# Unrounded single-precision attend step on two column halves of TensorE

## The diff under test

The exponentials are no longer split: the attend step multiplies them as plain float32 with plain float32 values. The values' tiles are stored with 64 columns in place of 128; the transposing matmul now adds their high and low parts through an identity folded to 64 columns (`ident_2`). The two tiles of a block go to two halves of the array's columns: j = 0 writes PSUM partitions 0 to 63, j = 1 partitions 64 to 127 of the same bank, and the projection's doubled weights add the halves up as before. Energies and the attend step still alternate block by block, now 20 blocks apart. The ring has 23 places, which take over the room of `phi` and `plo` and the freed room of the values; x stays where it is and is not loaded again. The evacuations on VectorE are one plain loop, and the turned maxima are asked for two blocks later.

```diff
-IN_VALUES, IN_X, IN_PROB, IN_WEIGHTS = range(4)
+IN_VALUES, IN_LOW, IN_HALF, IN_PROB, IN_WEIGHTS = range(5)
...
+LOW_PLACES = 2
+HALVES_PLACES = 2 * XBUF
+PLACES = ([(IN_VALUES, s) for s in range(VALUES_PLACES)] + [(IN_LOW, s) for s in range(LOW_PLACES)]
+          + [(IN_HALF, s) for s in range(3)] + [(IN_PROB, s) for s in range(SLOTS)]
+          + [(IN_HALF, s) for s in range(3, HALVES_PLACES)] + [(IN_WEIGHTS, 0)])
 RING = len(PLACES)
-AHEAD = RING - 2
-E_AHEAD = AHEAD + 2
+E_AHEAD = RING - 3
...
-            for n in range(NC):
-                sp.wait_ge(*lo_done(last_block((IN_X, n))))
-                sp.dma_start(xs[:, n, :, :], x[:, n, :, :]).then_inc(x_again[n], 16)
...
-                        last = mm(ps[:, turn_bank(n), t * P:(t + 1) * P], vstack[:, n % 2, t * P:(t + 1) * P],
-                                  ident_r[:], start=True, stop=True)
+                        last = mm(ps[:, turn_bank(n), t * D0:(t + 1) * D0], vstack[:, n % 2, t * P:(t + 1) * P],
+                                  ident_2[:], start=True, stop=True)
...
             def attend0(i):
                 n, u = divmod(i, U0)
 
-                pe.wait_ge(*lo_done(i))
+                pe.wait_ge(s0_exp, i + 1)
                 for j in range(2):
-                    for part in (phi, plo):
-                        last = mm(ps[:, n % 2, :], v0[:, 2 * u + j, :],
-                                  part[:, i % SLOTS, j * BANK:(j + 1) * BANK],
-                                  start=u == 0 and j == 0 and part is phi,
-                                  stop=u == U0 - 1 and j == 1 and part is plo)
+                    last = mm(ps[j * D0:(j + 1) * D0, n % 2, :], v0[:, 2 * u + j, :],
+                              ring(i)[:, j * BANK:(j + 1) * BANK], start=u == 0, stop=u == U0 - 1)
                 last.then_inc(s0_av, 1)
...
             for i in range(BLOCKS):
-                if i + AHEAD < BLOCKS and (i + AHEAD) % U0 == U0 - 1:
-                    turn_max((i + AHEAD) // U0)
                 if i + E_AHEAD < BLOCKS:
                     energy0(i + E_AHEAD)
+                turned = i + E_AHEAD - TURN_MAX_BEHIND
+                if turned < BLOCKS and turned % U0 == U0 - 1:
+
+                    turn_max(turned // U0)
...
-                if hi_on(i) == ON_ACT:
-                    round0(i)
...
-                if lo_on_pool(i):
-
-                    pool.wait_ge(*lo_done(i - 1))
-                    pool.wait_ge(*hi_done(i))
-                    nc.gpsimd.tensor_tensor(plo[:, i % SLOTS, :], ring(i), phi[:, i % SLOTS, :].bitcast(F32),
-                                            ALU.subtract).then_inc(lo_pool, 1)
...
+            for i in range(E_AHEAD, BLOCKS):
+                evacuate0(i)
+                if i % U0 == 0 or i == BLOCKS - 1:
+
+                    negate_max(NC - 1 if i == BLOCKS - 1 else i // U0 - 1)
```

More of the change, by code:

```diff
@@ L49 @@
 SLOTS = 4
-IN_VALUES, IN_X, IN_PROB, IN_WEIGHTS = range(4)
+IN_VALUES, IN_LOW, IN_HALF, IN_PROB, IN_WEIGHTS = range(5)
 VALUES_PLACES = 8
-PLACES = ([(IN_VALUES, 0), (IN_VALUES, 1)] + [(IN_X, n) for n in range(NC)] + [(IN_PROB, s) for s in range(SLOTS)]
-          + [(IN_VALUES, s) for s in range(2, VALUES_PLACES)] + [(IN_WEIGHTS, 0)])
+LOW_PLACES = 2
[3 more added lines that the diff above has]
+          + [(IN_HALF, s) for s in range(3, HALVES_PLACES)] + [(IN_WEIGHTS, 0)])
 RING = len(PLACES)
-AHEAD = RING - 2
-E_AHEAD = AHEAD + 2
+E_AHEAD = RING - 3
 EBUF = 3
@@ L72 @@
 MOVE_AT = 4
-SHARES_AT = BLOCKS - AHEAD + 6
+SHARES_AT = BLOCKS - 12
+TURN_MAX_BEHIND = 2
 FOLD_AT = 2 * P
-WO_AT = {BLOCKS - 18: 0, BLOCKS - 13: 3, BLOCKS - 12: 4, BLOCKS - 8: 5, BLOCKS - 6: 6, BLOCKS - 4: 1, BLOCKS - 2: 2}
+WO_AT = {BLOCKS - 18: 0, BLOCKS - 14: 3, BLOCKS - 12: 4, BLOCKS - 8: 5, BLOCKS - 6: 6, BLOCKS - 4: 1, BLOCKS - 2: 2}
 WO_ORDER = list(WO_AT.values()) + [NC - 1]
@@ L83 @@
 X1_ON_POOL = [4, 5, 6]
-ON_ACT, ON_POOL, ON_DVE = range(3)
-LAST = BLOCKS - AHEAD
 LOWS_AT = {NC - 3: 1}
@@ L101 @@
 QK_HI, QK_LO, VALUES, TURN, ENERGY, LOW = range(6)
[L104 to L114, removed]
 def values_on_pool(n):
@@ L219, in build @@
         prob = sb("prob", [P, SLOTS, WIDE], F32)
+        with nc.sbuf_tensor("ring_halves", [P, HALVES_PLACES, WIDE], F32) as ring_halves:
+            pass
         phi = sb("phi", [P, SLOTS, WIDE], F32R)
@@ L254, in build @@
         ident_r = sb("ident_r", [P, P], F32R)
+        ident_2 = sb("ident_2", [P, D0], F32R)
         gbo = sb("gbo", [P, CT], F32)
@@ L283, in build @@
         z_dram = nc.dram_tensor("z_dram", (QC, P, TPC), F32, kind="Internal").ap()
+        with nc.sbuf_tensor("v0s", [P, N], F32) as v0s:
+            pass
         v_low = sb("v_low", [P, NT * C], F32R)
-        v0 = v_low[:, 0:NT * 2 * D0].rearrange("p (t m) -> p t m", t=NT)
+        v0 = v0s[:, 0:NT * D0].rearrange("p (t m) -> p t m", t=NT)
+        ring_low = v0s[:, NT * D0:N].rearrange("p (s n) -> p s n", s=LOW_PLACES)
         k0lo = v_low[:, N:2 * N]
@@ L309, in ring @@
                 return ring_values[:, index, :]
-            if kind == IN_X:
-                return xs[:, index, :, :].rearrange("p k n -> p (k n)")
+            if kind == IN_LOW:
+                return ring_low[:, index, :]
+            if kind == IN_HALF:
+                return ring_halves[:, (index % 2) * XBUF + index // 2, :]
             return prob[:, index, :] if kind == IN_PROB else ring_weights[:, :]
@@ L324, in build @@
         x_loaded = [sem(f"x_loaded{n}") for n in range(NC)]
-        x_again = [sem(f"x_again{n}") for n in range(NC)]
         w0_loaded = sem("w0_loaded")
@@ L335, in build @@
         ident_rounded = sem("ident_rounded")
+        ident_halved = sem("ident_halved")
         consts_set = sem("consts_set")
@@ L355, in build @@
         s0_exp = sem("s0_exp")
[L356 to L360, removed]
         s0_av = sem("s0_av")
@@ L420, in build @@
         y_ready = sem("y_ready")
[L422 to L430, removed]
         def xlo0_done(n):
@@ L546, in project0 @@
                     if n == 0:
-                        pe.wait_ge(ident_rounded, 1)
+                        pe.wait_ge(ident_halved, 1)
                     if 1 <= n < NC - 1:
@@ L871, in copy_turned @@
                 act.wait_ge(p0_turned, n + 1)
-                nc.scalar.copy(v_low[:, cols(n)], ps[:, turn_bank(n), :]).then_inc(p0_vout, 1)
+                nc.scalar.copy(v0[:, n * TPC:(n + 1) * TPC, :],
+                               ps[:, turn_bank(n), 0:TPC * D0].rearrange("p (t m) -> p t m", t=TPC)).then_inc(p0_vout, 1)
             for n in range(XBUF - 2):
@@ L914, in exp0 @@
                                      accum_out=sums[:, i:i + 1]).then_inc(s0_exp, 1)
[L916 to L921, removed]
             def move_out0(n):
@@ L928, in move_wo @@
             def move_wo(n):
-                act.wait_ge(*lo_done(last_block((IN_PROB, WO_SLOT[n]))))
+                act.wait_ge(s0_av, last_block((IN_PROB, WO_SLOT[n])) + 1)
                 act.wait_ge(wo_done, WO_ORDER.index(n) + 1)
@@ L1122, in input1 @@
             def input1(n):
-                pool.wait_ge(x_again[n], 16)
                 pool.wait_ge(wo_scaled, X1_ON_POOL.index(n) + 1)
@@ L1183, in evacuate0 @@
                 if i >= RING:
-                    dve.wait_ge(*lo_done(i - RING))
-                elif kind == IN_X and index > 0:
-                    dve.wait_ge(*xlo0_done(index))
+                    dve.wait_ge(s0_av, i - RING + 1)
+                elif kind == IN_HALF:
+                    dve.wait_ge(p0_v, XBUF + index // 2 + 1)
                 elif kind == IN_WEIGHTS:
@@ L1225, in _ @@
                                     ALU.mult).then_inc(consts_set, 1)
+            dve.wait_ge(ident_rounded, 1)
+            nc.vector.tensor_tensor(ident_2[:], ident[:, 0:D0], ident[:, D0:P], ALU.add).then_inc(ident_halved, 1)
             for piece, n in ORDER0:
@@ L1231, in _ @@
             negate_max(0)
-            for i in range(U0, AHEAD):
+            for i in range(U0, E_AHEAD):
                 evacuate0(i)
@@ L1243, in fold_biases @@
                 nc.vector.tensor_tensor(gbv[:], bv1g[:], gbo[:], ALU.add).then_inc(fold_set, 1)
[L1245 to L1257, removed]
-                    fold_biases()
[L1259 to L1273, removed]
+            for i in range(E_AHEAD, BLOCKS):
+                evacuate0(i)
+                if i % U0 == 0 or i == BLOCKS - 1:
+                    negate_max(NC - 1 if i == BLOCKS - 1 else i // U0 - 1)
+                if i == E_AHEAD + 2:
+                    fold_biases()
+            dve.wait_ge(neg_set, NC)
+            nc.vector.tensor_reduce(neg_all[:], neg_max[:], AX.X, ALU.min).then_inc(all_max, 1)
+            sum_exponentials()
             dve.wait_ge(sum_full, 1)
@@ L1282, in input1 @@
             def input1(n):
-                dve.wait_ge(x_again[n], 16)
                 if n in WO_SLOT:
```

## What the kernel has to compute

```python
def _L0_conv_ref(x, Wq, bq, Wk, bk, Wv, bv, Wo, bo, gamma):
    q = _conv1x1(x, Wq, bq).reshape(b, -1, hw)      # 64 rows, as k and v
    k = _conv1x1(x, Wk, bk).reshape(b, -1, hw)
    v = _conv1x1(x, Wv, bv).reshape(b, -1, hw)
    energy = jnp.einsum('bcn,bcm->bnm', q, k)
    att = jax.nn.softmax(energy.reshape(b, hw * hw), axis=-1).reshape(b, hw, hw)
    out = jnp.einsum('bcm,bmn->bcn', v, att).reshape(b, -1, h, w)
    out = _conv1x1(out, Wo, bo)
    return gamma[0] * out + x
# then _L1_conv_ref: q, k of 32 rows, v of 256, softmax over each row, gamma[0] * out + x
```

## Baseline

| | us |
|---|---|
| median of 3 runs | 613.26 |
| span of the profiled execution, slowest core | 611.3 |
| spans of the 8 cores in it | 608.4 to 611.3 |
| TensorE busy | 575.9 (94%) |
| VectorE busy | 497.7 (81%) |
| ScalarE busy | 490.0 (80%) |
| GpSimd busy | 276.2 (45%) |

### One profiled run, no edit

One profiled execution on the slowest core, in us unless ns is written; L12 is line 12 of the kernel. 1 busy time (PEld: TensorE's weight loads), 2 busy tenths in 40 slices (PEclk: granted clock), 3 DMA queues, 4 the chain that ended last, 5 costly groups with the idle time before them and its releaser, 6 DMA issues.

```text
span 611.3 us, 7121 instructions; the slowest of 8 cores (608.4 to 611.3 us)
## 1 busy us (share of the span) xinstructions
PE 575.9 (94%) x2510; PEld 450.5 (74%) x2510; DVE 497.7 (81%) x627; ACT 490.0 (80%) x666; POOL 276.2 (45%) x125
## 2 busy tenths in 40 slices
PE   4998999999999999998998989999999999998996
PEld 2776777777777777775557977778788878886885
DVE  3798899999999999999988779886766778765334
ACT  4985999999999999999969636556788868885662
POOL 0863365665656665653329715965466500000000
PEclk9999899999999999999999999999999999999998
DMA  8200000000000000005300000000010002002000
GB/s 233 98 2 0 1 1 0 3 0 0 1 0 2 0 1 0 2 0 171 106 1 1 1 1 0 1 1 1 2 17 0 2 0 53 34 19 52 2 0 35
DMA packets 5494, 12.89 MB, mean 21 GB/s; under 512 B 1362, under 2 KB 1618, under 8 KB 5458
## 3 DMA queue, kind: packets, MB, share of 16 engines
q1 hardware_dynamic: 5458, 12.43, 7.1%
HBM read 10.29 MB, written 2.11 MB: 20 GB/s over the span
## 4 chain that ended last, share of the span: by engine, by line
PE 51%; ACT 22%; DVE 13%; issue 9%; POOL 2%; DMA 1%; SPq 0%; DVEq 0%
PE ps L763 28%; ACT phi L921 10%; ACT ring_values L913 5%; PE ps L750 5%; ACT xs L913 4%; PE ps L662 4%; PE ps L569 4%; PE ps L519 3%; DVE ring_values L1193 3%; PE ps L588 3%; PE ps L715 2%; ACT prob L913 2%; DVE plo L1265 2%; DMA xs<-x_in 1%; DVE xs L1193 1%
## 5 line engine op out<-in xcount | busy, mean ns | idle before, releaser
L588 PE MATMUL ps<-phi,v_low 128*128 128x512 f32 x256 | 107.3, 419 | 10.3 <-POOL plo L1113 6.7
L1386 DVE TENSOR_TENSOR plo<-prob,phi 128x1024 fp32r<-128x1024 f32 x64 | 90.0, 1406 | 32.5 <-ACT prob L1042 32.5
L1033 ACT ACTIVATE phi<-ps 128x1024 fp32r<-128x1024 f32 x64 | 65.6, 1025 | 62.1 <-PE ps L750 61.8
L569 PE MATMUL ps<-ks,qs 128*128 128x512 f32 x256 | 103.1, 403 | 1.0 <-DVE v_low L1167 0.8
L588 PE MATMUL ps<-plo,v_low 128*128 128x512 f32 x256 | 101.5, 396 | 0.0
L569 PE MATMUL ps<-v_low,qs 128*128 128x512 f32 x256 | 101.0, 394 | 0.0
L1153 POOL TENSOR_TENSOR att<-att,prob 128x1024 f32<-128x1024 f32 x30 | 74.0, 2467 | 39.7 <-DVE plo L1386 39.4
L1303 DVE TENSOR_REDUCE unit_neg<-ps 128x1 f32<-128x1024 f32 x48 | 58.7, 1223 | 37.6 <-PE ps L662 37.3
L588 PEld LDWEIGHTS ps<-phi,v_low 128*128 128x128 f32 x256 | 48.4, 189 | 35.3 <-POOL plo L1113 16.6
L763 PE MATMUL ps<-phi,v_low 128*128 128x512 f32 x256 | 69.5, 396 | 4.1 <-DVE att L1448 1.9
L763 PE MATMUL ps<-phi,v_high 128*128 128x512 f32 x256 | 69.8, 396 | 0.0
(11 more groups left out here) (149 smaller groups left out, 1156.0 us busy)
## 6 DMA issues: line engine op xcount, KB each, us to landing
xs<-x_in SPq DMA_DIRECT2D x16, 512.0 KB, 5.6
y_out<-xs SPq DMA_DIRECT2D x8, 256.0 KB, 2.2
att<-z_dram SPq DMA_DIRECT2D x4, 256.0 KB, 4.7
att<-w_parts SPq DMA_DIRECT2D x1, 384.0 KB, 12.7
att<-w_parts SPq DMA_DIRECT2D x1, 256.0 KB, 4.7
wo0s<-w_o SPq DMA_DIRECT2D x1, 128.0 KB, 12.4
ident<-identity SPq DMA_DIRECT2D x1, 64.0 KB, 8.4
z_dram<-rzg SPq DMA_DIRECT2D x4, 2.0 KB, 2.5
```

Of the source, the lines that this page charges most:

```text
L569: last = mm(dst[:, j, :], qs[:, t * P:(t + 1) * P], k0[:, cols(n)], start=k0 is ks, stop=k0 is k0lo)
L588: last = mm(ps[:, n % 2, :], v0[:, 2 * u + j, :], part[:, i % SLOTS, j * BANK:(j + 1) * BANK], start=u == 0 and j == 0 and part is phi, st ...
L1033: nc.scalar.activation(phi[:, u % SLOTS, :].rearrange("p (k n) -> p k n", k=2), banks, ACT.Exp).then_inc(s1_hi, 1)
L1386: nc.vector.tensor_tensor(plo[:, u % SLOTS, :], prob[:, u % SLOTS, :], phi[:, u % SLOTS, :].bitcast(F32), ALU.subtract).then_inc(s1_lo, 1)
```

## A guess before measuring

TensorE was taken to bound the kernel: 0.93 + 1.29 + 0.2 = 2.42 us a block, +48 us over 108 blocks, less some 7 us for the last 20 and x's reload. Sum 613 + 41, about 655 us, range 603 to 702.

## Measured

New time over old: 1.0213, so slower.

The changed kernel takes 626.22 us, the median of 5 runs (625.33 to 648.66), against 613.26 us before. The ratio is 1.0213 with a 95% interval of 1.0193 to 1.0233: slower by 13 us; whether by more or by less than 2%, the interval leaves open. In two of the five runs (647.74 and 648.66 us) the cores of one die had a granted clock down to 0.94 and took longer, and the ratio leaves such runs out on both sides. The forecast was 655 us, within 603 to 702.

What follows compares the result with a forecast made beforehand.

Steps and rivals of the forecast that it cites:

- the direction: Whole kernel: slower by over 2% at chance 0.67, within 2% at 0.13, faster by over 2% at 0.20.
- TensorE alone decides the new loop: Block loop: with rounding gone, evacuation at 1.22 us and exponential at 1.18 us cannot bound it; TensorE does.
- a plain product is two passes: Attend step: each plain float32 product of 512 columns is two passes, 0.86 us; two in sequence cost 1.72 us.
- own figure for no overlap: Whole kernel: if the two column halves do not overlap at all, it takes 700 us.
- three slots of time for the four passes of a block: Attend step: passes come in order and only neighbours of different halves overlap, so four take 1.29 us.
- the price of the trip: Each block: going from full array to halves and back empties the pipeline, estimated at 0.2 us a block.
- the end of the stage: Last 20 blocks, without energies, and the dropped reload of x: together they give back some 7 us.
- the forecast block: Block loop: 0.93 + 1.29 + 0.2 = 2.42 us a block, 0.44 more than 1.98; +48 us for 108 blocks.
- The sentence on the other side: Block loop: halves overlap fully, switching is free, a block takes 1.79 us, kernel about 588 us; faster by over 2%: 0.20.

## Looking back

### Why the direction was right and the size wrong

The change replaces four rounded attend matmuls of a block by two plain float32 products on the two column halves, with energies on the whole array between them, block by block. It was forecast at 655 us and took 626.22, against 613.26 before.

**The main cause of the slowdown is the trip to the column halves and back, once in each block, 0.345 us each.** About 107 trips in the loop cost 37 us. Without them the new block would take 0.93 + 0.855 = 1.785 us, 0.207 us less than the 213.16/107 = 1.992 us of before, a gain of 22 us. Only some 8 of these 22 would be matmul time, as eight rounded matmuls are 1.86 us. The rest is what the loop lost besides before, among it, from 80 to 280 us, 6.7 us of waits for remainders from GpSimd:

```profile
L588 PE MATMUL ps<-phi,v_low 128*128 128x512 f32 x202 | 81.8, 405 | 6.7 <-POOL plo L1113 6.7
```

With the energies and attend steps of four blocks put together, 81 trips fall away and every matmul stays: the kernel took 596.55 us, 29.7 less than the changed one (0.37 us a trip) and 2.7% less than before. With two together, 54 trips fewer, it took 607.3 us (0.35 us a trip).

**Right: TensorE alone decides the new loop.** The forecast took rounding off ScalarE (199.2 us of 200 busy), VectorE and GpSimd and held that what stays, evacuation and exponential, cannot bound it. After, TensorE is busy for 200 us of 200, ScalarE for 110.1 and VectorE for 116.9.

**Right: a plain product is two passes, 0.43 us each.** It was read from the projection of the kernel before. With the attend step in plain float32 on the whole array, nothing overlapping, the kernel took 697.78 us and a block 2.65 us, which is 4 x 0.43 + 0.93. The forecast's own figure for no overlap was 700 us, but that it lies so near is luck: it held 0.2 us a block, 22 us, for a trip that this kernel does not make, and gave 7 us back behind the last energies, where this kernel takes 49.4 us against 38.0, 11 more.

**Wrong: three slots of time for the four passes of a block.** The forecast held that the passes come in order, both of one half and then both of the other, and that only neighbours of different halves overlap: 1.29 us. Four attend steps in a row take 3.65 us and two 1.94, so a block takes 0.855 us, two slots. The trace that shows why has each block in one half only, even blocks in the first and odd in the second. Behind the last energies, where two such blocks stand together, a block's first pass starts 0.02 us after the first pass of the block ahead, which still had three passes to come in the other half, and all eight passes are done after 1.88 us, four slots and not seven. The halves run down their work side by side; program order binds within a half. That kernel took 722.85 us, since with energies between there is nothing in the other half to overlap with, and a block takes 2.99 us. This step was 1.29 - 0.855 = 0.435 us a block too dear, 47 us over 108 blocks, and it is the miss.

The Trainium skill, "TensorEngine Tiling (Array Packing)", Key Properties, says that different tiles can execute weight loads and matmuls in parallel; this trace agrees, with two float32 products of 512 columns in 0.855 us. The Trainium skill, "TensorE: Matmul & The Clock Gate", Part 3, section The mechanism, says that matmuls start and end strictly in the order of the program. In the trace with one half for each block the first block's passes start at 396.57 and 397.06 us and the second block's first at 396.59, though the code issues it behind all four of the first's. The starts do not keep that order, and the measurement decides.

**Mis-sized: the price of the trip, 0.2 us in the forecast.** It was estimated from a pipeline that empties, 0.395 - 0.23 us, as if once a block. The trace has it at both borders: the attend step begins 0.33 us behind the last energy matmul in place of 0.23, takes 1.01 us in place of 0.855 before the first energy matmul begins, and the second of those follows after 0.34 us in place of 0.23. The whole is 0.345 us, 0.145 too little in the forecast, or 16 us over 108 blocks the other way. That it is the shape and not the number format that costs is shown by the kernel on the whole array, where float32 and float32r alternate in the same way and no gap is left. The same page of the Trainium skill on tiling, Key Properties, states that changing the tiling mode, and not just the tile, drains TensorE; the trace agrees in that each change costs time, 0.345 us for there and back.

How much of this is the emptying and how much the weights, no run separates. In the changed kernel the weight loads of the attend step begin with its first matmul (both at 202.96 us), and the first of the energies begins with its matmul (both at 203.97), where within the energies each load begins about 0.23 us ahead (at 204.08 for the matmul at 204.31). The kernel before has the same picture behind a wait, on the whole array: weights and matmul start together, the matmul shows 0.50 us, and the next follows after 0.33 us in place of 0.23. So some 0.1 us of the trip may be a weight load that nothing hides.

```profile
273.98 0.19 PEld L588 LDWEIGHTS ps<-phi,v_low 128*128 128x128 f32 x1 [0.74 <-POOL plo L1113]
273.98 0.50 PE L588 MATMUL ps<-phi,v_low 128*128 128x512 f32 x1 [0.31 <-POOL plo L1113]
...
274.31 0.39 PE L588 MATMUL ps<-plo,v_low 128*128 128x512 f32 x1
```

That the number format costs nothing could be read before the change: the projection of the kernel before is plain float32 between rounded matmuls, and from its start at 284.15 us to the second rounded matmul behind it are 1.95 us, 4 x 0.43 + 0.23.

```profile
285.46 0.80 PE L588 MATMUL ps<-phi,v_low 128*128 128x512 f32 x1
286.10 0.39 PE L588 MATMUL ps<-plo,v_low 128*128 128x512 f32 x1
```

**Mis-sized, little: the end of the stage and the clock.** The forecast gave 7 us back for the last 20 blocks and for x that need not be loaded again. Measured are 3.3 us between the first attend step without energies behind it and the last projection, and 1.9 us at the loop's start, of which 0.93 is a block of energies that moved into the loop. No matmul waited for the reload before, so its going brought nothing that the trace shows. On the other side stand 1.8 us in the second layer, which is the same code: there the granted clock was 0.97 of full speed in the last 113 us, before 0.99, and one slow stretch of twelve matmuls behind a wait, 4.41 us against 2.87, is 1.5 of the 1.8.

Put together: the forecast block was 0.93 + 1.29 + 0.2 = 2.42 us, the real one 0.93 + 0.855 + 0.345 = 2.13. Two terms were off in opposite directions, and the larger error, on the overlap, set the sign of the miss. That the forecast had the direction right is luck: with the overlap as measured and its own 0.2 us for the trip, the block is 0.93 + 0.855 + 0.2 = 1.985 us, the 1.98 of before, and the kernel no slower. The sentence on the other side had the overlap right and the trip free, 588 us; with both terms as measured the sum is 613 + 108 x (2.13 - 1.98) less some 5, or 624 us. Two slips in the forecast's figures change nothing of this. It opens with 1.95 us a block and reckons with 1.98, which 200/101 gives; and its terms for the other side add up to 613 - 108 x 0.19 - 7 = 585.5 us, not 588.

### What to carry to other kernels

Count changes of the array's shape like instructions: here each trip to column halves and back costs 0.345 us, as much as one and a half rounded matmuls of 512 columns, so work on halves belongs in runs. Four blocks at a time turned 2.1% slower into 2.7% faster with the three PSUM buffers that were there. A product with few weight columns gains from halves only where the other half has work between the same two changes of shape.

### What the runs showed of the hardware that was not expected

- Two plain float32 products on two column halves, four passes, take 0.855 us; two passes in one half take 0.86. The second half came free.
- A half does not wait for passes of the other half that were issued ahead of its own: eight passes of two blocks, four for each half, start in pairs 0.02 us apart.
- Alternating plain float32 and float32r on the whole array leaves no gap: 1.95 us for four passes of 0.43 and one matmul of 0.23.
- The clock dips at different places. Before, it was granted at 0.51 of full speed (1.2 of 2.4 GHz) from 65.56 to 69.00 us, behind a wait of 0.65 us at the loop's start, and matmuls stood 0.43 us apart. After, the loop starts at full clock. The dip comes at the start of the second layer's last chunk: the granted clock is 0.72 from 565.93 to 567.26 us and 0.50 from there to 569.82, behind a wait of 1.87 us: twelve matmuls, up to the row at 570.34, take 4.41 us. Before, the same matmuls had a wait of 1.84 us in front of them and full clock, and took 2.87 us, so the wait alone does not decide. Either dip is worth about 1.5 us of the total.

```profile
565.93 1.54 PE L737 MATMUL ps<-phi,v_low 128*128 128x512 f32 x4 [1.87 <-DVE att L1382]
...
570.34 0.63 PE L724 MATMUL ps<-qs,ks 98*128 98x512 f32 x2
```

The kernel before, same place:

```profile
554.93 1.17 PE L763 MATMUL ps<-phi,v_low 128*128 128x512 f32 x4 [1.84 <-DVE att L1450]
...
557.80 0.62 PE L750 MATMUL ps<-qs,ks 98*128 98x512 f32 x2
```
